# A text-conditioned convolution layer: five serial stages merged into one block, and 16 of its 56 lags given to the matrix engine as diagonal matrices

## The chip, the cores and the metric

One Trainium2 chip; the kernel runs on one core of it. The metric is the device time of one execution in microseconds (us), the median of three runs. One further execution was recorded by the hardware profiler; its rows are quoted below. Engines are named as in the profile: PE (TensorE, the matrix engine; PEld is its weight load), DVE (VectorE), ACT (ScalarE), POOL (GpSimd), SP (SyncE).

## The reference

The kernel computes a decoder of four layers for 32 sequences of 56 positions with 128 channels, all in float32. The change touches one of its twelve stages, the cross-attention layer of layer 0. Its code in the reference after the attention, cut to what matters:

```
ct = attended @ Wv * text_mask                     # (B, T, 128), the conditioning
x  = layernorm(x_text, g_norm_in, b_norm_in)
x  = x * (1 + gate * (ct @ W_film_in[:, :D] + b)) + gate * (ct @ W_film_in[:, D:] + b)
dt, A, C = exp(log_dt), A_re + 1j * A_im, C_re + 1j * C_im        # 64 states per channel
dC = C * (exp(dt * A) - 1) / A
K  = 2 * real(sum_n dC[d, n] * exp(dt * A)[d, n] ** l)            # (128, 56): one filter per channel
y  = causal_conv(x, K) + x * D_skip                               # y[t] = sum_lag K[lag] * x[t - lag]
y  = y * (1 + gate * (ct @ W_film_out[:, :D] + b)) + gate * (ct @ W_film_out[:, D:] + b)
y  = y + x_text ;  then layernorm, feed-forward, layernorm
```

## The kernel before

Channels lie on the 128 partitions; the 32 x 56 = 1792 positions (`T`) lie along the free dimension, cut into four chunks (`NCH`) of 448 = 8 sequences x 56, which is what one PSUM bank (`k.bank(n)`) holds. The program is a list of blocks. In a block each engine has its own instruction list, and a block ends when all engines have reached its end, so nothing of one block overlaps the next. Inside a block `own = Chain(...)` lets DVE wait after each instruction for that instruction's own completion, so DVE's instructions there are strictly serial.

After the attention (`top_k_attention`, last instruction L2802 on ACT) this stage ran these blocks, one behind the other:

1. `conv_kernel`: DVE alone makes the filter `kern` (128 x 56). `precise_exp` of `dt` (128x1 instructions), `precise_exp` of 128x64 and the argument reduction, two sines on ACT (L2994, L2995), then the powers by doubling (1, 2, 4, 8, 16, 32, 56 lags, `complex_times`), a sum over the 64 states (L3043) and a doubling (L3044). PE does nothing.
2. `ct`: PE projects with `fc_wv` (four chunks), DVE multiplies by the mask (L3116).
3. `layer_norm` of `x_norm`: PE centres, ACT squares, PE averages, ACT takes Ln and Exp, DVE scales (L208) and shifts (L211).
4. `film` in: PE makes scale and shift (eight matrix products, L222), DVE does four instructions per chunk (L3061, L3062, L3065, L3066).
5. The convolution: DVE alone, one instruction for the skip term (L3126), then 56 instructions (L3128), one per lag, each a multiply-add over 128 x 32 x (56 - lag).
6. `film` out, as 4.
7. The residual sum (L3135). After it comes the next `layer_norm`, whose first matrix product is the end of the stretch looked at here.

A float32 matrix product shows in the trace as two instructions (x2).

Of the kernel before, what the change touches and what calls it, by code (L numbers as in the profile page):

```python
# [13 lines left out]
ALU = mybir.AluOpType  # L14
ACT = mybir.ActivationFunctionType
# [5 lines left out]
D = 128  # L21
NB = 32
S = 56
# [21 lines left out]
def ch(c):  # L45
    return slice(c * CH, (c + 1) * CH)
# [2927 lines left out]
def conv_kernel(k, vec, s4, kern):  # L2974
# [4 lines left out]
    PARTS = (6.28125, 0.0019353071795864769)  # L2979
    with ExitStack() as st:  # L2980
# [5 lines left out]
        with signals(nc, "angles_ready", "sines_ready", "own_s") as (angles_ready, sines_ready, own_s), \  # L2986
                nc.Block() as block:
            S4 = {n: t[:, :] for n, t in sm.items()}
            A_re, A_im, C_re, C_im = (s4[:, i, :] for i in range(4))

            @block.scalar
            def _(act):
                act.wait_ge(angles_ready, 1)
                act.activation(S4["sn"], S4["r"], ACT.Sin).then_inc(sines_ready, 1)  # L2994
                act.activation(S4["cs"], S4["t"], ACT.Sin).then_inc(sines_ready, 1)  # L2995

            @block.vector
            def _(dve):
                own = Chain(dve, own_s)
                dt = vec[:, 0:1]  # L3000
                precise_exp(own, dve, dt, S4["mag"][:, 0:1], S4["n"][:, 0:1], S4["r"][:, 0:1], bits[:, 0:1])
                own(dve.tensor_copy(dt, S4["mag"][:, 0:1]))
                own(dve.tensor_scalar(S4["ar"], A_re, dt, None, ALU.mult))
                own(dve.tensor_scalar(S4["ai"], A_im, dt, None, ALU.mult))
                precise_exp(own, dve, S4["ar"], S4["mag"], S4["n"], S4["r"], bits[:, :])
# [5 lines left out]
                for a in ("r", "t"):  # L3011
                    ins = dve.tensor_scalar(S4[a], S4[a], -3.1415925, 3.1415925, ALU.max, ALU.min)
                    own(ins)
                dve.sem_inc(angles_ready, 1)
                dve.wait_ge(sines_ready, 2)
# [14 lines left out]

                power, other = (S4["er"], S4["ei"]), (S4["gr"], S4["gi"])
                done = 1
                while done < S:
# [9 lines left out]
                own(dve.tensor_reduce(kern, z[0][:, :, :], AX.X, ALU.add))  # L3043
                own(dve.tensor_scalar(kern, kern, 2.0, None, ALU.mult))  # L3044


def film(k, w, bias, gate, ct, t, tmp):

    nc = k.nc
    with signals(nc, "scale_ready", "shift_ready", "own_s") as (scale_ready, shift_ready, own_s), nc.Block() as block:  # L3050
        @block.tensor
        def _(pe):
            project(pe, k, 0, w[:, 0:D], ct, scale_ready)
            project(pe, k, 4, w[:, D:2 * D], ct, shift_ready)

        @block.vector
        def _(dve):
            own = Chain(dve, own_s)
            for c in range(NCH):
                dve.wait_ge(scale_ready, c + 1)  # L3060
                own(dve.tensor_scalar(tmp[:, ch(c)], k.bank(c), bias[:, 0:1], gate, ALU.add, ALU.mult))  # L3061
                own(dve.scalar_tensor_tensor(out=t[:, ch(c)], in0=tmp[:, ch(c)], scalar=1.0, in1=t[:, ch(c)],  # L3062
                                             op0=ALU.add, op1=ALU.mult))
                dve.wait_ge(shift_ready, c + 1)
                own(dve.tensor_scalar(tmp[:, ch(c)], k.bank(4 + c), bias[:, 1:2], gate, ALU.add, ALU.mult))  # L3065
                own(dve.tensor_tensor(t[:, ch(c)], t[:, ch(c)], tmp[:, ch(c)], ALU.add))  # L3066


def film_conv_layer(k):
# [3 lines left out]
    q, cm, ct, y, tmp = k.w[0], k.w[1], k.w[2], k.w[3], k.w[4]  # L3073
    xi, out = k.w[0], k.w[1]
    bias_dram = nc.dram_tensor("mask_bias", (NB, NK), F32).ap()
    with ExitStack() as st:
# [7 lines left out]
        kern = k.sb(st, "kern", [D, S])  # L3084
# [20 lines left out]
        conv_kernel(k, vec, s4, kern[:, :])  # L3105
        with signals(nc, "ct_ready", "own_s") as (ct_ready, own_s), nc.Block() as block:
            @block.tensor
            def _(pe):
                project(pe, k, 0, wv[:, :], cm[0:DC, :], ct_ready)

            @block.vector
            def _(dve):
                own = Chain(dve, own_s)
                for c in range(NCH):
                    dve.wait_ge(ct_ready, c + 1)
                    own(dve.tensor_tensor(ct[:, ch(c)], k.bank(c), tmask[:, ch(c)], ALU.mult))  # L3116
        gate = vec[:, 1:2]
        layer_norm(k, k.xn, xi, vec[:, 2:3], vec[:, 3:4])
        film(k, wfilm[:, 0:2 * D], vec[:, 8:10], gate, ct, xi, tmp)
        with signals(nc, "own_s") as (own_s,), nc.Block() as block:  # L3120
            @block.vector
            def _(dve):
                own = Chain(dve, own_s)
                x3 = xi[:, :].rearrange("p (b t) -> p b t", t=S)
                y3 = y[:, :].rearrange("p (b t) -> p b t", t=S)
# [172 lines left out]
```

## Time and profile before

| | |
|---|---|
| median of three runs | 4344.0 us (4333.89, 4344.0, 4344.18) |
| profiled execution, its own time | 4339.81 us |
| its span, first to last instruction | 4338.0 us |
| mean granted clock of PE | 0.928 of 2.4 GHz |
| busy share of the span | PE 86%, PEld 54%, DVE 54%, ACT 42%, POOL 32% |
| stretch from DVE's first instruction of `conv_kernel` to PE's first of the next `layer_norm` | 691.32 to 868.53 us |

The shares are means over twelve stages with different limits. For a change to one stage only the 177.2 us of that stretch count, and how the instructions follow one another in it.

### The profile page before, as it was taken

Reading aid. Unit: us, or ns where it says so; the run is one execution under the profiler, and the core shown is the slowest. Engines: PE = TensorE matmul, PEld = TensorE weight load, DVE = VectorE, ACT = ScalarE, POOL = GpSimd, SP = SyncE. Lnnn points to the kernel's source line nnn. Section 1 sums busy time; section 2 is a strip of 40 time slices with the busy share of each in tenths; the row PEclk is TensorE's granted clock in tenths of the full one; section 3 lists DMA queues with packets and bytes.
Section 4 is the critical chain, followed back from the end, with each engine's and each line's share of the span. In section 5 each row is a group of like instructions: output and inputs, shape, how many; then the busy total and the mean of one; then the engine's idle time right before and its main releaser. Section 6 shows DMA issues by size and latency. Waiting matters only on the chain. (4 is left out here: it accounts for less than half of the span.)

```text
span 4338.0 us, 78772 instructions
## 1 busy us (share of the span) xinstructions
PE 3725.6 (86%) x29271; PEld 2326.6 (54%) x29271; DVE 2322.0 (54%) x4867; ACT 1830.8 (42%) x2761; POOL 1368.7 (32%) x868
## 2 busy tenths in 40 slices
PE   6998984169978999798699899999999978888788
PEld 2676763035456777453455455655556545555544
DVE  3778785821264555322898345555455455544633
ACT  4665651044443444344421344444444345555522
POOL 0554541000020000000565267676676722111200
PEclk8999995679989999899999899999999989999899
DMA  1222210001103333110000000000000000000077
GB/s 53 65 70 59 70 49 6 0 19 54 43 1 83 86 85 86 47 54 27 1 1 1 24 23 16 21 17 16 21 16 21 1 9 8 8 8 5 1 188 166
DMA packets 51607, 165.48 MB, mean 38 GB/s; under 512 B 18842, under 2 KB 20701, under 8 KB 51341
## 3 DMA queue, kind: packets, MB, share of 16 engines
q1 hardware_dynamic: 51469, 163.69, 13.6%
q8 instruction: 81, 1.33, 0.1%
q14 instruction: 57, 0.47, 0.0%
HBM read 162.41 MB, written 1.22 MB: 38 GB/s over the span
## 5 line engine op out<-in xcount | busy, mean ns | idle before, releaser
L1302 DVE TENSOR_REDUCE max_parts<-ps 112x3 f32<-112x1500 f32 x256 | 440.5, 1721 | 503.9 <-PE ps L1128 503.9
L1071 POOL TENSOR_TENSOR added_probs<-added_probs,probs_t 125x1792 f32<-125x1792 f32 x128 | 509.6, 3981 | 53.9 <-ACT probs_t L1279 44.3
L1279 ACT ACTIVATE probs_t<-ps 125x1792 f32<-125x1792 f32 x192 | 319.6, 1665 | 471.5 <-PE ps L1154 471.5
L1128 PE MATMUL ps<-keys_t,q_masked 32*112 32x500 f32 x1536 | 279.2, 617 | 42.4 <-DVE max_parts L1302 30.4
L1151 PE MATMUL ps<-q_masked,keys_t 32*125 32x224 f32 x3072 | 297.4, 369 | 1.9 <-ACT probs_t L1279 0.4
L2688 POOL TENSOR_SCALAR scores<-scores,top 112x1500 f32<-112x1500 f32 x32 | 178.1, 5565 | 305.0 <-DVEq L2913 305.0
L1797 ACT ACTIVATE hidden<-ps,expert_w 128x448 f32<-128x448 f32 x272 | 172.3, 634 | 240.1 <-PE ps L1768 217.3
L2428 POOL TENSOR_TENSOR faded<-state,work 128x256 f32<-128x256 f32 x112 | 125.5, 1121 | 446.8 <-issue 353.4
L1154 PE MATMUL ps<-neg_max_rows,ones 1*125 1x224 f32 x3072 | 260.8, 349 | 0.0
L1768 PE MATMUL ps<-x_norm,expert_w 128*128 128x448 f32 x544 | 220.0, 549 | 16.4 <-DMA expert_w<-in_L1f_e 8.4
L1151 PEld LDWEIGHTS ps<-q_masked,keys_t 32*125 32x125 f32 x3072 | 171.4, 181 | 96.2 <-issue 51.4
L406 POOL MEMSET vin<- 128x64 f32 x3 | 0.5, 154 | 700.6 <-SPq L373 700.6
L1071 POOL TENSOR_TENSOR added_probs<-probs_t 125x1792 f32<-125x1792 f32 x32 | 127.6, 3988 | 278.7 <-ACT probs_t L1279 278.7
L1783 PE MATMUL ps<-hidden,expert_w 128*128 128x448 f32 x544 | 215.2, 539 | 0.0
L2726 PEld LDWEIGHTS ps<-join_norm,exps 112*125 112x125 f32 x1536 | 190.6, 202 | 39.9 <-issue 39.2
L1814 DVE SCALAR_TENSOR_TENSOR gated<-ps,expert_w,gate_rows 128x448 f32<-128x448 f32 x64 | 43.8, 684 | 312.3 <-PE ps L1783 312.3
L2889 DVE MAX8 candidates<-scores 112x8 f32<-112x75 f32 x1280 | 182.7, 222 | 25.5 <-issue 16.1
L2710 PE MATMUL ps<-ctx_t,q_ctx 97*112 97x500 f32 x384 | 186.7, 613 | 9.3 <-DMA ctx_t<-mask_bias 9.3
L2726 PE MATMUL ps<-join_norm,exps 112*125 112x56 f32 x1536 | 189.4, 284 | 5.8 <-POOL exps L2689 4.8
L1167 PE MATMUL ps<-probs_t,values 125*32 125x224 f32 x3072 | 185.1, 359 | 0.0
L1154 PEld LDWEIGHTS ps<-neg_max_rows,ones 1*125 1x125 f32 x3072 | 179.3, 183 | 0.4
L829 PE MATMUL ps<-ctx_t,q_ctx 97*112 97x500 f32 x384 | 175.3, 593 | 2.4 <-ACT probs L932 1.9
(464 smaller groups left out, 7632.1 us busy)
## 6 DMA issues: line engine op xcount, KB each, us to landing
ctx_t<-in_ctx_t SPq DMA_DIRECT2D x64, 562.5 KB, 4.2
ctx_cols<-in_ctx_t SPq DMA_DIRECT2D x64, 562.5 KB, 4.5
ctx_r<-in_ctx_r SPq DMA_DIRECT2D x64, 509.2 KB
ctx_rows<-in_ctx_r SPq DMA_DIRECT2D x32, 509.2 KB
gate_rows<-gates_l SPq DMA_DIRECT2D x16, 896.0 KB, 5.4
expert_w<-in_L0f_e SPq DMA_DIRECT2D x9, 514.5 KB, 3.6
expert_w<-in_L1f_e SPq DMA_DIRECT2D x8, 514.5 KB, 3.7
ctx_r<-in_ctx_r SPq DMA_DIRECT2D x64, 59.1 KB
```

Of the source, the lines that this page charges most:

```text
L1071: pool.tensor_tensor(added[:, :, :, :], before, pt[:, u % 3], ALU.add).then_inc(units_added, 1)
L1128: mm = pe.matmul(k.bank(MAX_BANK + i % 3, 0, K3, p1=R), qm[group(g), par, at:at + R], kt[group(g), par, c * K3:(c + 1) * K3], start=True, ...
L1151: pe.matmul(k.bank(S_BANK + g, 256 * j, 256 * j + GS, p1=KW), kt[group(g), par, n * KW:(n + 1) * KW], qm[group(g), par, g * GS:(g + 1) * G ...
L1154: mm = pe.matmul(k.bank(S_BANK + g, 256 * j, 256 * j + GS, p1=KW), ones[32 * g:32 * g + 1, :], nrow[32 * g:32 * g + 1, par, :], start=Fals ...
L1167: mm = pe.matmul(k.bank(P_BANK, 0, GS, p0=32 * g, p1=32 * g + 32), v[:, par, n, group(g)], pt[:, u % 3, g, j, :], start=(n == 0), stop=(n ...
L1279: act.activation(pt[:, u % 3], score_banks(), ACT.Exp).then_inc(exp_done, 1)
L1302: dve.tensor_reduce(parts[:, par, 3 * w:3 * w + 3], k.ps[0:R, MAX_BANK:MAX_BANK + 3, 0:K3], AX.X, ALU.max).then_inc(tops_read, 1)
L1768: pe.matmul(k.bank(f), w1(par, f), k.xn[:, ch(c)], start=True, stop=True).then_inc(up_ready, 1)
L1783: mm = pe.matmul(k.bank(4 + c % 2), w2(par, f), hid[:, c % 2, f, :], start=(f == 0), stop=(f == FC - 1))
L2710: mm = pe.matmul(k.bank(3 * t + c, 0, K3, p1=R), qp[:, par, t * R:(t + 1) * R], cx.t[:, par, c * K3:(c + 1) * K3], start=True, stop=True)
L2726: mm = pe.matmul(k.bank(6 + n // KB, (n % KB) * S, (n % KB + 1) * S, p1=KW), ex[:, par, t, n * KW:(n + 1) * KW], joinn[:, par, t, :], star ...
L2889: mx = dve.max(cand[:, 8 * c:8 * c + 8], sc[:, par, t, c * PK:(c + 1) * PK])
```

## The change

The blocks 1 to 7 become one block, `film_and_convolve`, in which the engines wait for each other by semaphores only.

- PE: centres `x_norm`, projects `ct`, averages, makes all four modulations (`film(0)` to `film(3)`), and then computes lags 0 to 15 of the convolution. For each of the four chunks, 16 matrix products accumulate in one bank. The stationary operand of a lag is a 128 x 128 diagonal matrix with that lag's filter value of every channel; the moving operand is the view `x3[:, 8 sequences, 0:56-lag]`, and the result goes to the view `out3[:, :, lag:56]`, both with a gap at the end or the start of each sequence.
- ACT: squares, Ln, Exp; moves each modulation from PSUM to SBUF with gate and bias applied (16 instructions of 128x448); the two sines; and builds the 16 diagonal matrices (`diag`) from `k.ident` once `kern_ready` comes.
- DVE: three small instructions for the biases, the mask, the filter's first exponential, the layer norm's scaling (the shift goes into the next step), the rest of the filter up to 16 lags with the modulation of `xi` in between, the sum for lags 0 to 15 with `D_skip` added to lag 0, the rest of the filter, 40 lags into `y`, then PE's four banks added, and three instructions of 128x1792 for the output modulation and the residual.
- POOL: sets the first 16 positions of each sequence of `y` to zero, which DVE's 40 lags do not write.

```diff
+                for c in range(NCH):
+                    pe.matmul(k.bank(4 + c), k.centre[:, :], k.xn[:, ch(c)], start=True, stop=True).then_inc(centred, 1)
+                for c in range(NCH):
+                    pe.matmul(k.bank(c), wv, cm[:, ch(c)], start=True, stop=True).then_inc(ct_ready, 1)
+                for c in range(NCH):
+                    pe.wait_ge(squared, c + 1)
+                    pe.wait_ge(ct_masked, c + 1)
+                    pe.matmul(k.bank(c), k.avg[:, :], square[:, ch(c)], start=True, stop=True).then_inc(var_ready, 1)
+                pe.wait_ge(logged, NCH)
+                film(0)
+                pe.wait_ge(normed, NCH)
+                film(1)
+                film(2)
+                film(3)
+                pe.wait_ge(modulated, 1)
+                pe.wait_ge(film_moved, 4 * NCH)
+                for c in range(NCH):
+                    out3 = k.bank(c).rearrange("p (b t) -> p b t", t=S)
+                    for lag in range(PE_LAGS):
+                        if c == 0:
+                            pe.wait_ge(diag_ready, lag + 1)
+                        mm = pe.matmul(out3[:, :, lag:S], diag[:, lag, :], x3[:, c * BPC:(c + 1) * BPC, 0:S - lag],
+                                       start=(lag == 0), stop=(lag == PE_LAGS - 1))
+                    mm.then_inc(conv_ready, 1)
...
+                act.wait_ge(kern_ready, 1)
+                for lag in range(PE_LAGS):
+                    act.activation(diag[:, lag, :], k.ident[:, :], ACT.Copy, scale=kern[:, lag:lag + 1]).then_inc(diag_ready, 1)
...
+                dve.wait_ge(film_moved, 2 * NCH)
+                own(dve.scalar_tensor_tensor(out=xi[:, :], in0=xi[:, :], scalar=vec[:, 3:4], in1=mod[0][:, :], op0=ALU.add,
+                                             op1=ALU.mult))
+                own(dve.tensor_tensor(xi[:, :], xi[:, :], mod[1][:, :], ALU.add))
+                dve.sem_inc(modulated, 1)
...
+                    if done == PE_LAGS:
+                        add_powers(0, PE_LAGS)
+                        own(dve.tensor_tensor(kern[:, 0:1], kern[:, 0:1], vec[:, 12:13], ALU.add))
+                        dve.sem_inc(kern_ready, 1)
...
-                own(dve.tensor_scalar(y[:, :], xi[:, :], vec[:, 12:13], None, ALU.mult))
-                for lag in range(S):
-                    own(dve.scalar_tensor_tensor(out=y3[:, :, lag:S], in0=x3[:, :, 0:S - lag],
-                                                 scalar=kern[:, lag:lag + 1], in1=y3[:, :, lag:S], op0=ALU.mult,
-                                                 op1=ALU.add))
+                add_powers(PE_LAGS, S)
+                dve.wait_ge(gap_set, 1)
+                for lag in range(PE_LAGS, S):
+                    if lag == PE_LAGS:
+                        own(dve.tensor_scalar(y3[:, :, lag:S], x3[:, :, 0:S - lag], kern[:, lag:lag + 1], None, ALU.mult))
+                    else:
+                        own(dve.scalar_tensor_tensor(out=y3[:, :, lag:S], in0=x3[:, :, 0:S - lag],
+                                                     scalar=kern[:, lag:lag + 1], in1=y3[:, :, lag:S], op0=ALU.mult,
+                                                     op1=ALU.add))
+                for c in range(NCH):
+                    dve.wait_ge(conv_ready, c + 1)
+                    own(dve.tensor_tensor(y[:, ch(c)], y[:, ch(c)], k.bank(c), ALU.add))
+                own(dve.tensor_tensor(y[:, :], y[:, :], mod[2][:, :], ALU.mult))
+                own(dve.tensor_tensor(y[:, :], y[:, :], mod[3][:, :], ALU.add))
+                own(dve.tensor_tensor(y[:, :], y[:, :], k.xn[:, :], ALU.add))
```

On PE, between the attention and the next layer norm, the order was this before (`work` is any of the five working buffers; a branch ends or opens a block):

```order
L3107 UNCONDITIONAL_BRANCH
L222 MATMUL ps<-work,fc_wv 128x448 x4
L3106 UNCONDITIONAL_BRANCH
...
L171 MATMUL ps<-work,avg 128x448 x2
L159 UNCONDITIONAL_BRANCH
L3051 UNCONDITIONAL_BRANCH
L222 MATMUL ps<-work,fc_film 128x448 x8
L3050 UNCONDITIONAL_BRANCH
```

And this is PE's list now, for the same place, down to the fourth lag of the first chunk:

```order
L3010 UNCONDITIONAL_BRANCH
L3020 MATMUL ps<-x_norm,centre 128x448 x4
L3022 MATMUL ps<-work,fc_wv 128x448 x4
L3026 MATMUL ps<-work,avg 128x448 x4
L3016 MATMUL ps<-work,fc_film 128x448 x16
L3040 MATMUL ps<-work,lag_diag 128x448
L3040 MATMUL ps<-work,lag_diag 128x8x55
L3040 MATMUL ps<-work,lag_diag 128x8x54
L3040 MATMUL ps<-work,lag_diag 128x8x53
```

Centring now comes ahead of the projection, all 16 modulation products stand ahead of the convolution instead of eight on each side, and 64 products with diagonal matrices are new.

On DVE, at the end of the filter and the start of the convolution, the list now runs as follows; the powers of 32 lags stand between the first three rows and the rest, and the rows for 38 to 1 positions are left out:

```order
L3126 TENSOR_REDUCE kern<-powers_33 128x16
L3127 TENSOR_SCALAR kern<-kern 128x16
L3140 TENSOR_TENSOR kern<-kern,fc_vec 128x1
...
L3126 TENSOR_REDUCE kern<-powers_33 128x40
L3127 TENSOR_SCALAR kern<-kern 128x40
L3149 TENSOR_SCALAR work<-work,kern 128x32x40
L3151 SCALAR_TENSOR_TENSOR work<-work,kern 128x32x39
...
L3156 TENSOR_TENSOR work<-work,ps 128x448 x4
L3157 TENSOR_TENSOR work<-work,modulation_58 128x1792
L3158 TENSOR_TENSOR work<-work,modulation_59 128x1792
L3159 TENSOR_TENSOR work<-work,x_norm 128x1792
```

The single sum over states became two, the widest 16 lags and the skip term left DVE's list, and the additions of PE's banks stand behind all 40 lags.

## Rows read from the trace of the kernel before

**Rows 1.** Busy time per engine by block: us, PE, PEld, DVE, ACT, POOL, PEclk, DMA, GB/s

```profile
691.30:746.60 55.30, 0.00 (x0) 0.00 (x0) 49.39 (x145) 1.66 (x3) 0.00 (x0) 0.50 0.00 0
746.60:752.90 6.30, 5.08 (x8) 2.23 (x8) 2.50 (x4) 0.00 (x0) 0.00 (x0) 0.70 0.00 0
752.90:764.00 11.10, 6.73 (x16) 2.79 (x16) 4.55 (x8) 7.73 (x13) 0.00 (x0) 1.00 0.00 0
764.00:780.80 16.80, 7.89 (x16) 3.70 (x16) 10.95 (x16) 0.00 (x0) 0.00 (x0) 0.70 0.00 0
780.80:849.90 69.10, 0.00 (x0) 0.00 (x0) 66.64 (x57) 0.00 (x0) 0.00 (x0) 0.50 0.00 0
849.90:866.00 16.10, 7.63 (x16) 3.61 (x16) 10.94 (x16) 0.00 (x0) 0.00 (x0) 0.82 0.00 0
866.00:868.50 2.50, 0.00 (x0) 0.00 (x0) 2.02 (x1) 0.00 (x0) 0.00 (x0) 0.50 0.00 0
```

**Rows 2.** Timeline of DVE in the filter: start us, us, engine, line, instruction

```profile
691.32 0.15 DVE L2963 TENSOR_SCALAR fc_vec<-fc_vec 128x1 f32<-128x1 f32 x1 [19.64 <-PEq L2620]
...
696.46 0.20 DVE L2963 TENSOR_SCALAR s_ar<-s_ar 128x64 f32<-128x64 f32 x1
...
703.96 0.20 DVE L3012 TENSOR_SCALAR s_t<-s_t 128x64 f32<-128x64 f32 x1
...
704.68 0.23 DVE L3016 TENSOR_TENSOR s_er<-s_mag,s_cs 128x64 f32<-128x64 f32 x1 [0.53 <-ACT s_cs L2995]
...
725.98 0.23 DVE L2939 TENSOR_TENSOR s_er<-s_gr 128x64 f32<-128x64 f32 x1
...
742.03 3.88 DVE L3043 TENSOR_REDUCE kern<-powers 128x56 f32<-128x3584 f32 x1
```

**Rows 3.** Timeline of DVE in the convolution: skip term, lags 13 to 16, last lag

```profile
780.83 1.15 DVE L3126 TENSOR_SCALAR work<-work,fc_vec 128x1792 f32<-128x1792 f32 x1 [0.52 <-PEq L3050]
...
806.99 6.51 DVE L3128 SCALAR_TENSOR_TENSOR work<-work,kern 128x1376 f32<-128x1376 f32 x4
...
849.18 0.28 DVE L3128 SCALAR_TENSOR_TENSOR work<-work,kern 128x32 f32<-128x32 f32 x1
```

**Rows 4.** DVE groups by shape: count, busy us, mean ns, idle us before

```profile
L510 DVE TENSOR_REDUCE row_max<-probs 120x16 f32<-120x896 f32 x16 | 17.4, 1086 | 0.5
...
L208 DVE SCALAR_TENSOR_TENSOR work<-ps,fc_vec,work 128x448 f32<-128x448 f32 x12 | 8.2, 684 | 21.3 <-ACT work L188 21.0
...
L3116 DVE TENSOR_TENSOR work<-ps,text_mask 128x448 f32<-128x448 f32 x4 | 2.5, 625 | 3.8 <-PE ps L222 3.7
...
L3135 DVE TENSOR_TENSOR work<-work,x_norm 128x1792 f32<-128x1792 f32 x1 | 2.0, 2025 | 0.5 <-PEq L3050 0.5
```

**Rows 5.** ACT groups by shape

```profile
L184 ACT ACTIVATE work<-ps,eps 128x448 f32<-128x448 f32 x68 | 42.3, 623 | 0.0
L188 ACT ACTIVATE work<-work 128x448 f32<-128x448 f32 x68 | 39.2, 576 | 2.2
...
L2995 ACT ACTIVATE s_cs<-s_t 128x64 f32<-128x64 f32 x1 | 0.2, 239 | 0.0
```

**Rows 6.** The same windows view, at starts of PE's bursts and in a long one

```profile
746.60:750.30 3.70, 3.63 (x5) 1.85 (x6) 0.81 (x2) 0.00 (x0) 0.00 (x0) 0.50 0.00 0
764.10:767.30 3.20, 3.17 (x5) 1.56 (x6) 1.26 (x2) 0.00 (x0) 0.00 (x0) 0.50 0.00 0
887.00:908.00 21.00, 21.00 (x58) 10.59 (x56) 2.05 (x3) 8.36 (x14) 0.00 (x0) 1.00 0.00 0
```

**Rows 7.** Timeline of PE in that long burst (feed-forward)

```profile
890.33 3.17 PE L1854 MATMUL ps<-hidden,fc_ff 128*128 128x448 f32 x8
893.34 3.17 PE L1844 MATMUL ps<-work,fc_ff 128*128 128x448 f32 x8
```

**Rows 8.** PE groups of another stage: moving view with a step of 16 elements, and contiguous

```profile
L2470 PE MATMUL ps<-q_products,pick 128*128 128x256 f32 x224 | 111.4, 600 | 0.0
...
L2461 PE MATMUL ps<-products,head_ones 128*128 128x256 f32 x224 | 67.1, 381 | 0.0
```

**Rows 9.** Windows view at the end of the attention, just ahead of the stretch

```profile
680.00:686.00 6.00, 5.75 (x28) 5.58 (x27) 0.00 (x0) 0.21 (x1) 0.00 (x0) 0.50 0.00 0
```

More of the change, by code:

```diff
@@ L2985, in conv_kernel @@
         bits = k.sb(st, "s4_bits", [D, N], I32)
-        with signals(nc, "angles_ready", "sines_ready", "own_s") as (angles_ready, sines_ready, own_s), \
-                nc.Block() as block:
+        kern = k.sb(st, "kern", [D, S])
+        diag = k.sb(st, "lag_diag", [D, PE_LAGS, D])
+        fbias = k.sb(st, "film_bias", [D, 4])
+        mod = [k.sb(st, f"modulation{i}", [D, T]) for i in range(4)]
+        names = ("ct_ready", "ct_masked", "centred", "squared", "var_ready", "logged", "rstd_ready", "normed", "bias_made",
+                 "film_ready", "film_moved", "angles_ready", "sines_ready", "modulated", "kern_ready", "diag_ready", "gap_set",
+                 "conv_ready", "own_s")
@@ L2991, in _, with move @@
             @block.scalar
             def _(act):
+                act.preload_act_table_set("natural_log_exp_and_others")
+                def move(m):
+                    for c in range(NCH):
+                        act.wait_ge(film_ready, m * NCH + c + 1)
+                        act.activation(mod[m][:, ch(c)], k.bank(m % 2 * 4 + c), ACT.Identity, scale=gate,
+                                       bias=fbias[:, m:m + 1]).then_inc(film_moved, 1)
+                for c in range(NCH):
+                    act.wait_ge(centred, c + 1)
+                    act.activation(square[:, ch(c)], k.bank(4 + c), ACT.Square).then_inc(squared, 1)
@@ L2993, in _ @@
+                for c in range(NCH):
+                    act.wait_ge(var_ready, c + 1)
+                    act.activation(square[:, ch(c)], k.bank(c), ACT.Ln, bias=k.eps5[:, :]).then_inc(logged, 1)
+                    act.wait_ge(logged, c + 1)
+                    act.activation(square[:, ch(c)], square[:, ch(c)], ACT.Exp, scale=-0.5).then_inc(rstd_ready, 1)
+                act.wait_ge(bias_made, 1)
+                move(0)
+                move(1)
                 act.wait_ge(angles_ready, 1)
@@ L3000, in _ @@
                 dt = vec[:, 0:1]
+                own(dve.tensor_scalar(fbias[:, :], vec[:, 8:12], gate, None, ALU.mult))
+                for m in (0, 2):
+                    own(dve.tensor_scalar(fbias[:, m:m + 1], fbias[:, m:m + 1], 1.0, None, ALU.add))
+                dve.sem_inc(bias_made, 1)
+                for c in range(NCH):
+                    dve.wait_ge(ct_ready, c + 1)
+                    own(dve.tensor_tensor(ct[:, ch(c)], k.bank(c), tmask[:, ch(c)], ALU.mult))
+                    dve.sem_inc(ct_masked, 1)
                 precise_exp(own, dve, dt, S4["mag"][:, 0:1], S4["n"][:, 0:1], S4["r"][:, 0:1], bits[:, 0:1])
@@ L3004, in _ @@
                 own(dve.tensor_scalar(S4["ai"], A_im, dt, None, ALU.mult))
+                for c in range(NCH):
+                    dve.wait_ge(rstd_ready, c + 1)
+                    own(dve.scalar_tensor_tensor(out=xi[:, ch(c)], in0=k.bank(4 + c), scalar=vec[:, 2:3], in1=square[:, ch(c)],
+                                                 op0=ALU.mult, op1=ALU.mult))
+                    dve.sem_inc(normed, 1)
                 precise_exp(own, dve, S4["ar"], S4["mag"], S4["n"], S4["r"], bits[:, :])
@@ L3042, in _ @@
                         power, other = other, power
[L3043 to L3066, printed above, removed]
@@ L3104, in film_conv_layer @@
         top_k_attention(k, q, wka[:, :], bias_dram, cm[0:DC, :])
[L3105 to L3125, printed above, removed]
[L3126 to L3136 removed]
+        film_and_convolve(k, vec, s4, wv[:, :], wfilm, tmask, cm[0:DC, :], ct, xi, y)
         layer_norm(k, y, xi, vec[:, 4:5], vec[:, 5:6])
```

38 lines of the change are left out of this document (27 added, 11 removed).

## The prediction

> **What bounds the stretch now.** I read the windows view cut at the block borders first [rows 1]. In the filter block PE is busy 0 us of 55.3 and DVE 49.4; in the convolution block PE 0 of 69.1 and DVE 66.6. These are 124 of the 177.2 us, and DVE alone sets them. In the other blocks PE and DVE take turns: of the layer norm's 11.1 us DVE works 4.6, of each film block's 16 to 17 us it works 11. DVE is busy 147.0 us in all (the sum of its column), so even a perfect overlap with unchanged DVE work would save only 30 us; more needs DVE work taken away. Then I read DVE's timeline in the filter [rows 2] and the convolution [rows 3], to have each piece from the start of its first instruction to the start of the next piece, gaps of the serial chain included. Other stages hold nothing that changes. So the sum is: how long is DVE's new list from 691.3 us on, and is anything it waits for later than it?
>
> **DVE's new list, piece by piece.**
>
> 1. Front, until `ct` is masked. PE now does eight products (16 instructions) before the last mask. It comes from a stretch with the clock granted at 0.50 although it was 96% busy [rows 9], so I start it at 1.2 GHz. Two bursts stayed there for 3.2 and 3.7 us, at five instructions each [rows 6]. At full clock eight instructions of 448 columns follow each other in 893.34 - 890.33 = 3.01 us, 0.376 us each [rows 7]; at half, 0.75. So 5 x 0.75 + 11 x 0.376 = 7.9 us, then some 0.3 us latency and one mask instruction of 0.63 [rows 4]: **8.8 us**. The three bias instructions and the other masks lie under it. Bounds: 6.0 + 0.9 = 6.9 us if the clock is at once full, 12.9 if it never rises.
> 2. First exponential, 691.32 to 696.46 [rows 2]: **5.1**. Under it ACT does Ln and Exp. The averages can start when the projection is through, at about 699.5; four chunks at 0.62 + 0.58 us [rows 5] end near 705.0, and DVE asks at 705.2. Cover is thin: each us of lateness there is a us of time. I take 0, bound +2.
> 3. Four scalings, 0.684 each [rows 4] with 0.04 gap: **2.9**. The shift instruction (L211) is gone.
> 4. Second exponential and argument reduction, 696.46 to 703.96 + 0.20 [rows 2]: **7.7**.
> 5. Modulation of `xi`: one three-operand instruction of 1792 elements and one addition. The addition costs 2.03 [rows 4]; the other I scale from the lag rows (below): 2.08. **4.2** with gaps. It waits for eight moved modulation chunks: `film(0)` starts when the last Ln is done (about 704.4), four products at half clock again if the pause cooled it (about 5 us), `film(1)` 3 us, plus one move of 0.62: 713.2, against 715.8 when DVE asks. Hidden, by 2.6 us. The sine wait of 0.53 us [rows 2] now hides under it.
> 6. Powers up to 16 lags, 704.68 to 725.98 [rows 2]: **21.3**.
> 7. Sum over states for 16 lags: two rows, 896 elements in 1.086 [rows 4] and 3584 in 3.88 [rows 2], give 1.04 ns per element, so 1024 elements take 1.22; with two small instructions and gaps **1.7**. `kern_ready` is at 691.3 + 51.7, with 0.4 for the semaphore instructions (item 12) about 743.4.
> 8. Powers up to 56, 725.98 to 742.03 [rows 2]: **16.05**.
> 9. Sum for 40 lags, 2560 elements: 2.82 + 0.3 = **3.1**. Items 7 and 9 replace one piece of 4.1.
> 10. Forty lags. The row of 6.51 us [rows 3] holds lags 13 to 16; with 33.3 ns less per lag (from 1.55 at lag 16 down to 0.28 at lag 55, [rows 3]) lag 16 starts at about 811.95. The last ends at 849.46. So 37.5 us stay, and lag 16 becomes a one-source multiply: the 1792-element one takes 1.15 [rows 3], so 1280 take about 0.9 instead of 1.55. **36.9**. What left is 780.83 to 811.95, 31.1 us.
> 11. Four additions from PSUM at 0.625 plus gap [rows 4], **2.7**; three instructions of 1792 at 2.03 [rows 4], **6.2**; end of block 0.5. The film-out block (16.1 us) and two block ends are gone for this.
> 12. DVE now issues about 12 separate semaphore instructions. The filter has one today, inside the 0.52 us from 704.16 to 704.68 [rows 2], which two sines of 0.24 [rows 5] nearly fill; I take 0.05 each, **0.6**, bounds 0 and 1.2.
>
> Sum: 8.8 + 5.1 + 2.9 + 7.7 + 4.2 + 21.3 + 1.7 + 16.05 + 3.1 + 36.9 + 2.7 + 6.2 + 0.5 + 0.6 = 117.8 us, against 177.2. **Gain 59.4 us.**
>
> **Is PE in time?** PE's convolution starts with the first diagonal at about 743.7. ACT makes 16 of 128x128: between 0.24 for 64 elements and 0.58 for 448 [rows 5], about 0.3 us each, faster than PE uses them. Columns: 8 x (56 + 55 + ... + 41) = 6208 a chunk, 24832 in all, in two instructions each. At 0.376 / 448 = 0.84 ns per column that is 41.6 us, plus 1.9 for a start at half clock: done at 787.2. DVE asks for the first bank at 691.3 + 107.75 + 0.5 = 799.5. PE is hidden by 12.3 us even for its last bank. This needs three things that no row here shows for just this form: gapped views at full rate, the load of a new matrix hidden, and full clock.
>
> On the load: in the long burst PEld works 10.59 us for 56 loads, 0.19 each, inside PE's unbroken 21.0 us [rows 6]; the instructions start 0.376 us apart, which is what their columns alone take at 2.4 GHz (2 x 448 / 2.4 = 373 ns). The load is hidden. The narrowest lag takes 328 x 0.84 = 275 ns, still over 190. The Trainium skill (TensorE: Matmul & The Clock Gate, "Measured speedup vs the span model") says a weight load overlaps a running product only where the row groups differ, which these full-height matrices never do. The trace contradicts that here; by that rule PE would need 24 us more.
>
> **Rivals.**
>
> - *Loads not hidden for gapped views.* 128 loads x 0.19 = 24.3 us: PE ends at 811.5, the last addition at 812.2 instead of 802.2. Gain 49.4: about 4290. Against it: rows 6 and 7. Chance 0.04.
> - *Gapped views at half rate.* A moving view with a step of 16 elements takes 600 ns for 256 columns where a contiguous one takes 381 [rows 8]. A full-rate instruction lasts about 165 ns longer than its spacing (381 - 256 x 0.84), so the columns take 435 against 215 ns: twice as long. In this change runs of 41 to 55 elements are contiguous, so I expect one price per run, not per element. If it were twice for the 15 gapped lags: 3.0 + 77.9 + 1.9 us, PE ends near 826.5, and the time is 25 us above the forecast: about 4305. The Trainium skill (Advanced Engine Details and Errata, "PSUM Cachelines") says that any non-contiguous pattern in PSUM slows products significantly and that elements should be adjacent in pairs; here the output view begins at odd elements in half the lags. Chance 0.09.
> - *PE's clock stays at half,* as in the attention's end [rows 9]. That stretch has 56-column products behind each load; the burst with 448 columns was granted full clock [rows 6]. 83.2 us from 743.7: 4305 as well. Chance 0.03.
> - *Slower than before.* The gap costs on both sides: the moving read doubles as in rows 8 and the accumulating gapped write doubles it again. 3.0 + 155.8 + 1.9 us put PE's end at 904.4 and the time at about 4383. It decides from 2.36 ns per column on (the 117.3 us from 743.7 to 861.0, over 49664 columns), 2.8 times the full rate. For it: no gapped write shows anywhere in these rows. Against: the one slow row is only twice the price. Chance 0.02.
> - *The hand-over does not work:* DVE stands in the new waits of items 1, 2 and 5 for more than my bounds, 5 to 12 us in all: 4285 to 4292. Chance 0.10, the milder part of it inside the forecast's range.
>
> **The numbers.** The profiled execution took 4339.8 us, so 4339.8 - 59.4 = 4280.4. The median of the runs is 4344.0, but one of three is 4333.9, so the profiled one lies between; I put 4281. The unchanged rest can differ by the same 5 us either way. My forecast with its own range, 4271 to 4289, has 0.72; the rivals above 0.28. Range 4269 to 4301: it takes in the unhidden loads, the slow hand-over and part of the half rate; below it there is only item 1 at its best (-1.9) and the spread of the runs. A run-to-run difference of 0.3%, 13 us, is about what a measurement of this kernel can tell from none. Only PE at over 2.1 ns per column brings the time within that or above: same 0.02, slower 0.02, faster 0.96.
>
> **What the changed profile would show.** Stretch from DVE's first bias instruction to the next layer norm's first product: 118 us. Idle time of DVE ahead of its first addition from PSUM: none. PE's 128 diagonal instructions in about 43 us, 0.28 to 0.38 us apart after the first 4 us, done 12 us before DVE asks. DVE idle only in the front, about 4 us before the masks, and under 1 us at scaling and modulation. The forecast is wrong if DVE waits on `conv_ready`, or if the sum of its waits ahead of `kern_ready` passes 8 us.

## The result and the profile after

The changed kernel takes 4281.3 us (median of four runs, 4278.97 to 4286.01), the kernel before took 4343.9 us beside it. The ratio is 0.986, with a 95% interval of 0.9846 to 0.9875: faster, by 62.6 us of medians or 1.4%. Forecast were 4281 us. The profiled execution took 4280.82 us with a span of 4279.0 us, which is 59.0 us less than before. The same kernel once more, four runs, beside the experiments:

> The changed kernel itself beside the other three: 4281, stretch 118.4 us.

Measured: 4281.29 us, ratio 0.9856 (0.9841 to 0.987).

The gain lies in the stretch that was looked at. From DVE's first instruction of the block to PE's first of the next layer norm it is now 812.73 - 694.30 = 118.4 us; it was 177.2. That is 58.8 of the 59.0 us. The timeline of DVE after, the rows that open each step of the sum (start us, us, engine, line, instruction; what answers to [rows 2, 3]):

```profile
694.30 0.23 DVE L3078 TENSOR_SCALAR film_bias<-fc_vec 128x4 f32<-128x4 f32 x1 [19.64 <-PEq L2620]
...
700.43 2.94 DVE L3084 TENSOR_TENSOR work<-ps,text_mask 128x448 f32<-128x448 f32 x4 [5.53 <-PE ps L3022]
...
703.52 0.15 DVE L2963 TENSOR_SCALAR fc_vec<-fc_vec 128x1 f32<-128x1 f32 x1
...
708.68 0.69 DVE L3092 SCALAR_TENSOR_TENSOR work<-ps,fc_vec,work 128x448 f32<-128x448 f32 x1
709.53 2.35 DVE L3092 SCALAR_TENSOR_TENSOR work<-ps,fc_vec,work 128x448 f32<-128x448 f32 x3 [0.16 <-DVE work L3092]
712.02 0.20 DVE L2963 TENSOR_SCALAR s_ar<-s_ar 128x64 f32<-128x64 f32 x1
712.44 0.20 DVE L2954 TENSOR_SCALAR s_n<-s_ar 128x64 f32<-128x64 f32 x1 [0.22 <-DVE s_ar L2963]
...
720.06 2.08 DVE L3105 SCALAR_TENSOR_TENSOR work<-work,fc_vec,modulation 128x1792 f32<-128x1792 f32 x1 [0.16 <-DVE s_t L3102]
...
724.35 0.22 DVE L3110 TENSOR_TENSOR s_er<-s_mag,s_cs 128x64 f32<-128x64 f32 x1
...
745.65 1.22 DVE L3126 TENSOR_REDUCE kern<-powers 128x16 f32<-128x1024 f32 x1
...
763.48 2.82 DVE L3126 TENSOR_REDUCE kern<-powers 128x40 f32<-128x2560 f32 x1
...
766.55 0.89 DVE L3149 TENSOR_SCALAR work<-work,kern 128x1280 f32<-128x1280 f32 x1
767.47 35.92 DVE L3151 SCALAR_TENSOR_TENSOR work<-work,kern 128x1248 f32<-128x1248 f32 x39
803.43 2.59 DVE L3156 TENSOR_TENSOR work<-work,ps 128x448 f32<-128x448 f32 x4
806.05 2.02 DVE L3157 TENSOR_TENSOR work<-work,modulation 128x1792 f32<-128x1792 f32 x1
```

Read only the brackets first. DVE waits 5.5 us for PE in the front; behind that there is no wait over 0.22 us down to the end, and none at all ahead of the four additions from PSUM at 803.43. So DVE's own list is the length of the stretch.

PE and ACT beside it, from the same timeline:

```profile
694.30 5.34 PE L3020 MATMUL ps<-x_norm,centre 128*128 128x448 f32 x8 [0.54 <-PEq L2620]
698.16 0.33 PEld L3020 LDWEIGHTS ps<-x_norm,centre 128*128 128x128 f32 x1 [0.41 <-issue]
698.73 0.19 PEld L3020 LDWEIGHTS ps<-x_norm,centre 128*128 128x128 f32 x1 [0.23 <-issue]
699.48 3.17 PE L3022 MATMUL ps<-work,fc_wv 96*128 96x448 f32 x8
...
704.11 0.58 ACT L3061 ACTIVATE work<-work 128x448 f32<-128x448 f32 x1
...
707.50 0.58 ACT L3061 ACTIVATE work<-work 128x448 f32<-128x448 f32 x1
707.52 13.99 PE L3016 MATMUL ps<-work,fc_film 128*128 128x448 f32 x32 [1.86 <-ACT work L3059]
708.64 0.72 ACT L3051 ACTIVATE modulation<-ps,film_bias,fc_vec 128x448 f32<-128x448 f32 x1 [0.57 <-PE ps L3016]
...
712.52 3.73 ACT L3051 ACTIVATE modulation<-ps,film_bias,fc_vec 128x448 f32<-128x448 f32 x5 [0.60 <-PE ps L3016]
...
747.37 4.79 ACT L3072 ACTIVATE lag_diag<-ident,kern 128x128 f32<-128x128 f32 x16 [22.05 <-DVEq L3141]
747.91 44.55 PE L3040 MATMUL ps<-work,lag_diag 128*128 128x448 f32 x128 [26.40 <-ACT lag_diag L3072]
...
812.73 3.32 PE L173 MATMUL ps<-work,centre 128*128 128x448 f32 x4 [20.27 <-PEq L3000]
```

PE's 128 instructions with diagonals end at 747.91 + 44.55 = 792.46; DVE asks at 803.43. The slack is 11.0 us. Two windows on PE's convolution (columns as in [rows 1]) show the clock: half at first, then nearly full, with every weight load (23.07 us of them) inside 40.00 busy us of PE out of 40.00.

```profile
748.00:752.00 4.00, 4.00 (x6) 1.99 (x7) 3.79 (x7) 4.00 (x15) 0.00 (x0) 0.50 0.00 0
752.00:792.00 40.00, 40.00 (x122) 23.07 (x122) 38.77 (x36) 0.15 (x1) 0.00 (x0) 0.99 0.00 1
```

The groups of L3040 by shape give the price of a column (engine, line, shape, count, busy us, mean ns):

```profile
L3040 PE MATMUL ps<-work,lag_diag 128*128 128x400 f32 x8 | 3.3, 498 | 0.0
...
L3040 PE MATMUL ps<-work,lag_diag 128*128 128x328 f32 x8 | 2.9, 438 | 0.0
```

60 ns for 72 columns are 0.83 ns each, the 0.84 of [rows 7]. Runs of 41 to 50 elements with gaps between them cost what contiguous ones do.

### The profile page after: what moved, and what is told of

Read it like the earlier page. It is cut to its first block and busy times, and to the rows that moved or that the text cites. A ratio compares the mean times of both kernels' runs of the same rounds, so it can differ in the third digit from the quotient of the medians.

```text
span 4279.0 us, 78952 instructions
## 1 busy us (share of the span) xinstructions
PE 3767.8 (88%) x29399; PEld 2352.0 (55%) x29399; DVE 2280.2 (53%) x4828; ACT 1844.5 (43%) x2793; POOL 1364.9 (32%) x869
## 5 line engine op out<-in xcount | busy, mean ns | idle before, releaser
L1302 DVE TENSOR_REDUCE max_parts<-ps 112x3 f32<-112x1500 f32 x256 | 440.7, 1721 | 503.8 <-PE ps L1128 503.8
L1071 POOL TENSOR_TENSOR added_probs<-added_probs,probs_t 125x1792 f32<-125x1792 f32 x128 | 509.4, 3980 | 54.2 <-ACT probs_t L1279 44.6
L1768 PE MATMUL ps<-x_norm,expert_w 128*128 128x448 f32 x544 | 220.2, 549 | 16.1 <-DMA expert_w<-in_L0f_e 8.1
```

The source lines that it names most:

```text
L1071: pool.tensor_tensor(added[:, :, :, :], before, pt[:, u % 3], ALU.add).then_inc(units_added, 1)
L1302: dve.tensor_reduce(parts[:, par, 3 * w:3 * w + 3], k.ps[0:R, MAX_BANK:MAX_BANK + 3, 0:K3], AX.X, ALU.max).then_inc(tops_read, 1)
L1768: pe.matmul(k.bank(f), w1(par, f), k.xn[:, ch(c)], start=True, stop=True).then_inc(up_ready, 1)
```

## The experiments

The stretch is measured in each as above. All ratios are to the kernel before on the same chip.

**One block, no product on PE.** Is the gain the merging of blocks or the 16 lags?

```diff
-                        mm = pe.matmul(out3[:, :, lag:S], diag[:, lag, :], x3[:, c * BPC:(c + 1) * BPC, 0:S - lag],
-                                       start=(lag == 0), stop=(lag == PE_LAGS - 1))
...
-                add_powers(PE_LAGS, S)
+                add_powers(0, S)
-                for lag in range(PE_LAGS, S):
+                for lag in range(S):
```

> One block as in the change, but all 56 lags stay with VectorE and TensorE does no convolution. If the time is the length of VectorE's serial list, this list grows against the changed kernel by lag 0 as a multiply (1.2 us), lags 1 to 15 (27.8), lag 16 as a multiply-add instead of a multiply (0.7), less one sum over states instead of two (-0.6) and less four additions from PSUM (-2.6): +26.4, so 4308 us, 36 below the kernel before. If the merging as such brought nothing and the lags everything, it would come near 4344; if the merging brought everything, near 4281.

Measured: 4310.9 us, ratio 0.9937 (0.9916 to 0.9957), stretch 145.1 us. DVE's lag row of the timeline:

```profile
761.64 65.32 DVE L3135 SCALAR_TENSOR_TENSOR work<-work,kern 128x1760 f32<-128x1760 f32 x55
```

The merging alone takes 177.2 - 145.1 = 32.1 us off, the 16 lags on top of it the other 26.7; expected were 26.4.

**The 16 lags alone, in the old blocks.**

```diff
+                for c in range(NCH):
+                    out3 = k.bank(c).rearrange("p (b t) -> p b t", t=S)
+                    for lag in range(PE_LAGS):
+                        mm = pe.matmul(out3[:, :, lag:S], diag[:, lag, :], x3[:, c * BPC:(c + 1) * BPC, 0:S - lag],
+                                       start=(lag == 0), stop=(lag == PE_LAGS - 1))
...
-                for lag in range(S):
+                for lag in range(PE_LAGS, S):
...
+                for c in range(NCH):
+                    dve.wait_ge(conv_ready, c + 1)
+                    own(dve.tensor_tensor(y[:, ch(c)], y[:, ch(c)], k.bank(c), ALU.add))
```

> The blocks of before, but in the convolution block TensorE takes lags 0 to 15 by diagonal matrices. VectorE's 40 lags take 36.9 us there, TensorE's 128 instructions 44.6 us from 0.6 us on (as in the changed kernel's trace), so here TensorE would set the block: about 46.8 us instead of 69.1, a gain of 22 us, 4322. If VectorE's list alone counted, the gain would be 69.1 less 40.5, 28.6 us: 4315.

Measured: 4317.5 us, ratio 0.9951 (0.9935 to 0.9968), stretch 152.2 us, 25.0 less than before. The timeline of the convolution block shows the same PE work in another place:

```profile
780.52 43.45 PE L3137 MATMUL ps<-work,lag_diag 128*128 128x448 f32 x128 [9.51 <-ACT lag_diag L3145]
780.55 0.89 DVE L3157 TENSOR_SCALAR work<-work,kern 128x1280 f32<-128x1280 f32 x1 [0.58 <-POOL work L3128]
...
824.08 0.62 DVE L3164 TENSOR_TENSOR work<-work,ps 128x448 f32<-128x448 f32 x1 [4.71 <-PE ps L3137]
```

Here PE starts with DVE instead of 19 us ahead of its lags (747.91 against 766.55), and DVE waits 4.7 us for the last bank. The head start that the kernel after has, because it sums lags 0 to 15 before it raises the powers to 56, is what hides PE. The 25.0 us lie between the two expected gains, 22 and 28.6: the block is bound by PE, as the first of them has it, but that counted 44.6 us for PE, which takes 43.45 here, and left out the film block behind. From its first product to the residual sum this one takes 14.7 us; it was 16.0. PE starts it at a granted clock of 1.00 (825.23 to 829.24) where it was 0.65 before (849.99 to 854.00).

**Step of one element replaced by steps of 56.** Does a gapped view become dear, and from where? Same products, streamed position by position across the eight sequences.

```diff
-                        mm = pe.matmul(out3[:, :, lag:S], diag[:, lag, :], x3[:, c * BPC:(c + 1) * BPC, 0:S - lag],
+                        mm = pe.matmul(out3[:, :, lag:S].rearrange("p b t -> p t b"), diag[:, lag, :],
+                                       x3[:, c * BPC:(c + 1) * BPC, 0:S - lag].rearrange("p b t -> p t b"),
```

> The changed kernel, with the same 64 products of the convolution streamed in another order: position outside, sequence inside, so that both the moving view and the PSUM view step 56 elements from one element to the next. If TensorE pays no price for gaps: 4281. If only the read doubles, as for the step of 16 elements in the trace of before: TensorE's 44.6 us become some 86, it ends about 28 us after VectorE asks, 4310. If the write to PSUM doubles it again: some 169 us, 4390. It tells what the runs of 41 to 55 adjacent elements spare the change.

Measured: 4319.6 us, ratio 0.9957 (0.9943 to 0.9972), stretch 152.7 us.

```profile
742.43 91.47 PE L3040 MATMUL ps<-work,lag_diag 128*128 128x448 f32 x128 [26.41 <-ACT lag_diag L3073]
...
811.22 0.62 DVE L3157 TENSOR_TENSOR work<-work,ps 128x448 f32<-128x448 f32 x1 [11.99 <-PE ps L3040]
834.01 0.62 DVE L3157 TENSOR_TENSOR work<-work,ps 128x448 f32<-128x448 f32 x1 [22.17 <-PE ps L3040]
```

The burst is 2.05 times as long (91.47 / 44.55). At full clock the price is a little higher: DVE gets the last two banks 22.79 us apart, so a chunk of 2 x 6208 = 12416 columns takes 1.84 ns a column, 2.19 times the 0.84 of [rows 7]. The mean over the whole burst, slow start included, is 1.84 ns too (91.47 us over 49664 columns), so the half clock at the start (granted 0.50 from 742.43 to 746.00), which costs the kernel after some 2.9 us, costs next to nothing here. The price is about that of [rows 8], though now reads and writes both step: the two sides do not multiply. No run steps the write alone, so what it costs by itself is not shown. The price that the prediction feared exists, then, but it belongs to a step at every element, not to a gap behind a run of 41 to 55. It is also a test of DVE's waiting: the lateness comes out one to one, 34.2 us of waits for 34.3 us more of stretch. Expected were 28 us, from 86 us of PE instead of 91.5.

**32 lags on PE.** Where does PE become the bound?

```diff
-PE_LAGS = 16
+PE_LAGS = 32
```

> 32 instead of 16 lags for TensorE, ready when the powers of 32 lags are. VectorE's list gets 21 us shorter, so if its length alone set the time: 4260. But TensorE can start only 12 us later and has 41472 columns in two instructions each at 0.84 ns, 69.4 us and 1.9 for a start at half clock; it would end at about 831 us of the span, where VectorE now ends its additions at 806: 4307. So the theory of the cover says slower than the change by 26 us.

Measured: 4305.9 us, ratio 0.9928 (0.9909 to 0.9947), stretch 143.7 us.

```profile
754.06 72.58 PE L3040 MATMUL ps<-work,lag_diag 128*128 128x448 f32 x256 [36.60 <-ACT lag_diag L3072]
...
826.75 0.62 DVE L3156 TENSOR_TENSOR work<-work,ps 128x448 f32<-128x448 f32 x1 [16.83 <-PE ps L3040]
```

Counted from the start of the stretch PE begins 10 us later (its filter values need the powers to 32) and works 28 us longer, while DVE is ready for the first bank 21 us earlier: it then stands still for 46.6 us in three waits. 16 lags lie on the DVE-bound side and 32 far on the other.

**The front filled.** The 5.5 us that DVE waits in the front have work for them further down: the first exponential needs nothing of PE, so it goes ahead of the masks; the second goes ahead of the scalings, and five small instructions of the filter (the reciprocal among them) under ACT's sines.

```diff
-                for c in range(NCH):
-                    dve.wait_ge(ct_ready, c + 1)
-                    own(dve.tensor_tensor(ct[:, ch(c)], k.bank(c), tmask[:, ch(c)], ALU.mult))
-                    dve.sem_inc(ct_masked, 1)
...
+                    dve.wait_ge(ct_ready, c + 1)
+                    own(dve.tensor_tensor(ct[:, ch(c)], k.bank(c), tmask[:, ch(c)], ALU.mult))
+                    dve.sem_inc(ct_masked, 1)
+                precise_exp(own, dve, S4["ar"], S4["mag"], S4["n"], S4["r"], bits[:, :])
+                for c in range(NCH):
...
-                precise_exp(own, dve, S4["ar"], S4["mag"], S4["n"], S4["r"], bits[:, :])
```

> The changed kernel with VectorE's list in another order only: the first exponential (5.1 us) goes ahead of the four masks, where VectorE stands idle for 5.5 us in the changed kernel's trace; the scaling of the layer norm goes behind the second exponential and the five instructions for 1/|A|^2 ahead of the modulation, so that nothing new is waited for. If the front's wait lies on the path and can be filled: 5 us less, a stretch of 113.4 instead of 118.4 us, 4276. If the masks or the chain of ScalarE then come later by as much, no change: 4281.

Measured: 4273.4 us, ratio 0.9851 (0.9837 to 0.9866), stretch 113.2 us, 5.2 less than after. The wait was real idle time and could be filled. The medians are 7.9 us apart; what goes beyond the stretch is within the spread of the runs (4263.6 to 4281.3 here).

**20 lags, and an addition on POOL.** With the front filled, the slack of 11 us should carry four more lags, and POOL could add the residual to the last modulation.

The edit of both, and below it that of the second alone:

```diff
+MORE = 4
...
-                    for lag in range(PE_LAGS):
+                    for lag in range(PE_LAGS + MORE):
...
+                    if done == 32:
+                        add_powers(PE_LAGS, PE_LAGS + MORE)
+                        dve.sem_inc(kern_ready, 1)
```

```diff
+                pool.wait_ge(film_moved, 4 * NCH)
+                pool.tensor_tensor(mod[3][:, :], mod[3][:, :], k.xn[:, :], ALU.add).then_inc(gap_set, 1)
-                own(dve.tensor_tensor(y[:, :], y[:, :], k.xn[:, :], ALU.add))
```

> The same, with lags 16 to 19 on TensorE too, their filter values summed once the powers of 32 lags are there. VectorE's list gets shorter by 5.6 us; TensorE gets 4928 columns more, 8.3 us, and had 11 us of slack. By the theory of the cover both ends nearly meet: VectorE waits about 1.2 us for the last bank and the stretch falls by 4.4 us more, to 109 us, 4272. If TensorE were already the bound: 3 to 8 us slower than the run with 16 lags.

> The same, and GpSimd adds the residual x_norm to the last modulation (128x1792, about 4 us by its own rows of that size) while VectorE works on the filter; VectorE's last addition of 2.03 us goes. Stretch 107 us, 4270. A rival: GpSimd and VectorE slow each other while both read SBUF, and the filter instructions beside it take longer by what was saved: no change from the run before.

Measured: 4385.2 us, ratio 1.0093 (1.0066 to 1.012), and 4362.6 us, ratio 1.0069 (1.0043 to 1.0095). The stretches are 108.3 us, as expected, and 109.6, and still the first kernel is 104 us slower than the one after the change and 113 slower than expected. The loss is not in the stretch: the trace shows it between 2400 and 3500 us, in the loop of a later cross-attention layer whose code is unchanged. On the page, the instruction queue of the kernel after, and then of the one with 20 lags (packets, MB, share):

```profile
q8 instruction: 82, 1.34, 0.1%
```

```profile
q8 instruction: 163, 2.67, 0.3%
```

and in the timeline of that later loop, with 20 lags, PE stands idle in front of an instruction for which the profile shows nothing that it waited for (`issue`):

```profile
2591.83 0.59 PE L1136 MATMUL ps<-ident,neg_max 112*32 112x112 f32 x16 [3.11 <-issue]
```

Four lags add 16 products to PE's code, which are 32 product instructions and 32 loads, so 64 instructions ahead of that loop. So the theory became: where the loop lies in PE's code decides whether it is fetched again.

**The place in the code.** Dummy products of eight columns in PE's pause ahead of the first diagonal shift everything behind them; one is four PE instructions. Against the kernel with the filled front the codes of the three kernels expected below are longer by 256 (20 lags and 48 dummies), 64 (16 dummies) and 128 (32 dummies). The edit with 48:

```diff
+                for _ in range(48):
+                    pe.matmul(k.bank(4, 0, 8), k.centre[:, :], k.xn[:, 0:8], start=True, stop=True)
```

> The run with 20 lags lost some 120 us in a later stage, the cross attention of layer 2, where TensorE stood idle with nothing waited for, and its queue of fetched instructions had 163 packets instead of 82 (16 KB each, so 256 instructions of 64 bytes if all are of that size). All kernels that showed 81 to 83 differ from the kernel before by 0, 256 or 512 TensorE instructions (loads and products) in this stage; the slow two by 256 + 64. This run adds 48 products with 8 columns (192 more instructions) in TensorE's pause before the convolution, into a bank that nobody reads, so that the difference is 512. Theory of the place in the code: 82 to 84 packets, stretch 109 us, 4270. Rival (buffers at other addresses in SBUF, or the later stage's own state): still 160 packets and about 4385.

> The run with 16 lags and the filled front, 4273, with 16 such products (64 instructions) added in TensorE's pause, no other edit, the same buffers. Theory of the place in the code: some 155 to 163 fetched packets and 80 to 120 us lost in the later stage: 4350 to 4390. Rival: no change but the products themselves in a pause, 4273.

> The kernel with the filled front and 16 lags on TensorE, with 32 dummy products (two instructions for each of their four columns blocks' work in all: 128 more TensorE instructions) in TensorE's pause before the first diagonal. The same place in the code moved by 64 cost 105 us. If any place in the code but a few makes the later loop fetch its instructions again, the instruction queue carries about 163 packets and the time is 4350 to 4390 us; if only a zone of places does it and 128 is outside of it, 82 or 83 packets and about 4273 us. The stretch of the convolution takes 113 to 114 us by either.

| lags on PE, dummies | PE's code, instructions more than with the filled front | q8 packets | us | ratio |
|---|---|---|---|---|
| 16, none | 0 | 82 | 4273.4 | 0.9851 (0.9837 to 0.9866) |
| 16, 16 | 64 | 163 | 4378.6 | 1.0067 (1.004 to 1.0095) |
| 16, 32 | 128 | 82 | 4275.9 | 0.9851 (0.9834 to 0.9867) |
| 20, none | 64 | 163 | 4385.2 | 1.0093 (1.0066 to 1.012) |
| 20 and POOL's addition, none | 64 | 154 | 4362.6 | 1.0069 (1.0043 to 1.0095) |
| 20, 48 | 256 | 83 | 4270.0 | 0.9833 (0.9815 to 0.9851) |

Sixteen idle products cost 105 us (ten executions from 4343.9 to 4396.1), and with 32 the ratio is the 0.9851 of none. More work does not explain it, nor do the extra lags: the 64 is what the three slow rows share and the others do not.

The loop itself can be measured from the first to the last of its 512 instructions L1136 (the two times behind the durations), with 0 and then with 64 instructions more:

```profile
L1136 PE MATMUL ps<-ident,neg_max x512: 257/258/283, 2381.1 to 3369.1; 112*32 112x112 f32 x171
```

```profile
L1136 PE MATMUL ps<-ident,neg_max x512: 257/259/394, 2388.5 to 3491.1; 112*32 112x112 f32 x171
```

It takes 988.0 us and 1102.6 us. With 128 and 256 more it takes 988.0 again, and 987.8 in the kernel before; with 20 lags and no dummies 1096.6, with POOL's addition and no dummies 1068.1. So the loss is in this loop. The windows view over exactly this loop, 0 and then 64:

```profile
2381.10:3369.10 988.00, 944.60 (x12332) 580.69 (x12332) 501.06 (x429) 405.38 (x279) 675.50 (x215) 1.00 0.06 17
```

```profile
2388.50:3491.10 1102.60, 1031.44 (x12330) 633.94 (x12332) 500.99 (x429) 406.53 (x279) 675.52 (x215) 0.91 0.06 17
```

and the instruction queue in the same two windows (packets, MB, share):

```profile
q8 instruction: 16, 0.26, 0.1%
```

```profile
q8 instruction: 97, 1.59, 0.6%
```

The work is the same. The 81 packets more are all that the whole run has more (163 against 82), so code is fetched again and again while the loop runs: between 2600 and 3200 us there are 50 packets with 64 instructions more and none with 0. The packets do not name an engine; PE's waits do. Of the 114.6 us PE is idle for 27.8 us more (71.2 against 43.4): it stands 34.8 us at `issue`, against none. For the other 86.8 us it is busy longer with the same instructions: its granted clock is 0.91 over the loop where it is 1.00 in every kernel without these pauses. A quarter of the loss is waiting for code, then, and three quarters are the lower clock that goes with it. DVE's wait for that PE, over the whole run (group of L1302, 0 and then 64), shows the same:

```profile
L1302 DVE TENSOR_REDUCE max_parts<-ps 112x3 f32<-112x1500 f32 x256 | 440.6, 1721 | 503.9 <-PE ps L1128 503.9
```

```profile
L1302 DVE TENSOR_REDUCE max_parts<-ps 112x3 f32<-112x1500 f32 x256 | 440.6, 1721 | 618.9 <-PE ps L1128 618.9
```

115 us more of waiting answer to the 114.6 us of the loop; the medians differ by 105, the spans of the two profiled executions by 121. Shown is that the place of the code decides, that the fetches in the loop rise from 16 to 97, and that both parts of the loss come with them. Open is the rule by which a place is bad: 64 is, and 0, 128 and 256 are not.

**POOL's addition with the code in a good place.** The 48 dummies go into the kernel with 20 lags and POOL's addition.

```diff
+                for _ in range(48):
+                    pe.matmul(k.bank(4, 0, 8), k.centre[:, :], k.xn[:, 0:8], start=True, stop=True)
```

> The run with 20 lags and GpSimd's addition, with the same 192 instructions added. Its own stretch was 109.6 us from ScalarE's table load to the next layer norm's, as TensorE ended last there; theory: the same here and 82 to 84 packets, 4270. Rival: 154 packets and 4363 again.

Measured: 4271.3 us, ratio 0.9834 (0.9818 to 0.985), 83 packets, stretch 109.8 us. DVE has one instruction of 2.0 us fewer, and the stretch is 1.7 us longer than without POOL's help. The timeline says why:

```profile
718.54 0.23 DVE L2939 TENSOR_TENSOR powers<-s_hr,fc_s 128x64 f32<-128x64 f32 x1
718.55 4.04 POOL L3011 TENSOR_TENSOR modulation<-modulation,x_norm 128x1792 f32<-128x1792 f32 x1 [26.32 <-ACT modulation L3056]
...
718.80 3.87 DVE L2940 TENSOR_TENSOR s_t<-s_hi,s_ci 128x64 f32<-128x64 f32 x1
722.71 0.23 DVE L2941 TENSOR_TENSOR powers<-powers,s_t 128x64 f32<-128x64 f32 x1
```

An instruction of DVE that takes 0.23 us in the same kernel without POOL's addition takes 3.87 us and ends when POOL's does: 3.6 us lost for 2.0 won. Without the dummies it is the same, 3.86 us, so PE's dummies have no part in it. The Trainium skill (SBUF — State Buffer, "SBUF: two separate sides") says that a GpSimd instruction and a DVE instruction with two SBUF inputs take a shared pair of ports as an exclusive lock for the whole instruction. The trace agrees, 3.87 us against 4.04.

## Why the prediction was right, and where its steps were off

The mechanism was the predicted one: DVE's own list sets the stretch, PE is hidden, no wait takes the place of the ones removed. Of the sum, step by step (predicted; measured from the first timeline above):

- Front 8.8; 703.52 - 694.30 = 9.2. PE stayed at half clock for about six instructions, not the five of [rows 6]: its loads still take 0.33 us at 698.16 and 0.19 from 698.73 on. The idle time before the masks is 5.5 us; the list of what the profile would show says about 4, but item 1 itself leaves 5.3 (8.8 less 0.6 for the biases and 2.9 for four masks).
- First exponential 5.1; 5.2, and the first scaling follows at 708.68 without a wait. But the cover was not thin. Item 2 compared DVE's first scaling with the end of the last chunk on ACT. The code waits chunk by chunk: the first scaling needs only the first chunk, whose Exp ends at 704.11 + 0.58 = 704.69, 4.0 us earlier, and even the last ends at 708.08.
- Four scalings 2.9; 3.3. Behind each of them stands a semaphore instruction, and DVE is idle for 0.15 us there instead of 0.04.
- Second exponential 7.7; 8.0: 0.22 us idle behind its first instruction and 0.15 behind its last, at 719.91.
- Item 12, the semaphore instructions, was too small: 0.05 us each, 0.6 in all. Wherever one stands in this list, behind the last mask, the scalings, 719.91, 724.20 and 747.27, DVE is idle for 0.14 to 0.16 us instead of 0.03 or 0.04, so each costs 0.11 to 0.12. The eight that nothing covers make 0.9 us. Steps 1 to 11 without the item make 117.2, measured are 118.4; with 0.3 for PE's clock in the front and 0.2 for the pause at 712.22 this accounts for the difference to within 0.2 us. No semaphore instruction stands at that pause; it comes again in the repeat of the kernel, and its cause is open.
- Modulation 4.2; 4.3, with no wait for `film_moved`. ACT moves a chunk in 0.72 us, not in the 0.62 assumed from [rows 5]; yet the eighth is through at 716.25, 22.0 us into the stretch (predicted: 21.9), 3.7 us before DVE asks.
- Powers to 16 lags 21.3; 21.3. Sum 1.7; 1.8. Powers to 56: 16.05; 16.1. Sum 3.1; 3.1.
- Forty lags 36.9; 36.9, the one-source multiply 0.89 for 0.9.
- Additions 2.7; 2.6. The rest 6.7; 6.7.

**PE in time.** Predicted start 52.4 us into the stretch, length 43.5, slack 12.3; measured 53.6, 44.55, 11.0. The burst is longer because the half clock lasted nearly 5 us and not for five instructions. The load is hidden and the gaps are free, by the windows and groups after. The rule of the Trainium skill (TensorE: Matmul & The Clock Gate, "The mechanism"), by which full-height loads would not overlap and PE would need 24 us more, does not hold in this trace: 122 loads of 0.19 us lie inside an unbroken 40 us of products.

**The rivals.** Loads not hidden: no, as above. Gapped views at half rate: no for runs, and the element steps show what it would have looked like, 4319.6 us. The Trainium skill's rule on non-contiguous patterns in PSUM (Advanced Engine Details and Errata, "PSUM Cachelines") does not show in the kernel after (0.83 ns per column); the element steps are 2.19 times dearer, but they step on the reading side too, so they do not test it alone. The 77.9 us of this rival should be 77.2 by its own price, which changes nothing. Clock at half throughout: no, it was half for nearly 5 us and then full. Slower than before: with reads and writes both stepping the price is about two, not four, so its 2.36 ns per column were not reached even there (91.47 us over 49664 columns are 1.84). Waits in the hand-over: beyond what item 1 has, only the pauses of 0.14 to 0.22 us above.

**The total.** Predicted gain of the stretch 59.4, measured 58.8; the rest of the kernel changed by 0.2 us of span. That the rest stayed put was assumed, not argued. The kernels with 64 more PE instructions show that it can move by 105 us without a line of it being touched; this change adds 64 products, which are 128 instructions and 128 loads, so 256, and met none of it. The prediction had no term for this and no reason why it should be nothing; that the total came out to 0.3 us was luck in this respect. A prediction on this kernel would have been right to name it as a rival.

## What to carry to other kernels

Add up the serial engine's list piece by piece and then check each hand-over for who is later; when PE is hidden, the order in which its inputs are finished counts beside its speed: here lags 0 to 15 before the powers to 56 gave PE a start of 19 us. Ask of a strided view how long its contiguous runs are. After any edit compare the packets of the instruction queue, and look at stages that were not touched: a loss there can be the place of the code, which a few idle instructions test.

## What the runs showed of the hardware

- A float32 product whose views consist of runs of 41 elements or more with gaps in between costs 0.83 ns a column at full clock; with a step of 56 elements on both sides it costs 1.84, 2.19 times as much.
- PE's code moved by 64 instructions: 163 instead of 82 packets on the instruction queue, all of the extra ones in one loop, which takes 1102.6 instead of 988.0 us: 27.8 us more idle, 86.8 us more busy at a granted clock of 0.91 instead of 1.00. By 128 or 256: 82 and 83 packets, no loss.
- A separate semaphore instruction on DVE, in a chain that waits for each completion: 0.15 us idle behind it instead of 0.04.
- POOL's addition of 1792 elements (4.04 us) held up a DVE instruction of 0.23 us for 3.87 us.
